# One recurrent layer's input built another way: norms, transposes and the mirrored reverse half

## The diff under test

The second norm is one power of `rowsq + eps2` (the constant factor goes into `g_lng2`), and stage 3 itself norms the rows into `r_rows`, which now holds all 64 batches, batch q beside batch q + 32. Stage 4 is 8 rounds of four full 128x128 transposes over four banks; both halves are copied out scaled and shifted as before, so partitions 0 to 63 hold batches 0 to 31 and 64 to 127 batches 32 to 63, the latter with time turned round. An input product is two products of 128 columns: one with `g_ih`, one with `g_ihs`, its halves of rows exchanged (loaded by DMA early), which reads time from the other end and writes its four steps turned round. The columns of the reverse direction's state are thus in the other order, and the store to `big2` puts them back. TensorE's set-up products for stage 7 move between the rounds, VectorE's copies of them before the last round, and the residual of the last groups is put behind the norms.

```diff
         def second_norm(i):
             first = (i - 2) * 4
-            q, r = part(rstd2, first, 4), part(rstd, first, 4)
-            for k in range(2):
-                if k == 0:
-                    pool.wait_ge(ln_rstd, i + (LN[2] - 1))
-                else:
-                    pool.wait_ge(r_n2, i * 5 - 9)
-                    pool.sem_inc(r_go, 1)
-                nc.gpsimd.tensor_tensor(q, part(rowsq, first, 4) if k == 0 else q, r, ALU.mult).then_inc(r_n2, 1)
-            pool.wait_ge(r_n2, i * 5 - 8)
-            pool.sem_inc(r_go, 1)
-            nc.gpsimd.tensor_tensor(q, q, eps[:, 0:1].to_broadcast([128, 4]), ALU.add).then_inc(r_n2, 1)
-            pool.wait_ge(r_n2, i * 5 - 7)
+            q = part(rstd2, first, 4)
+            pool.wait_ge(ln_var, i + (LN[2] + 1))
+            nc.gpsimd.tensor_tensor(q, part(rowsq, first, 4), eps2[:, 0:1].to_broadcast([128, 4]), ALU.add).then_inc(r_n2, 1)
+            pool.wait_ge(r_n2, i * 2 - 3)
             pool.sem_inc(r_go, 1)
             nc.gpsimd.tensor_tensor(q, q, half_neg[:, 0:1].to_broadcast([128, 4]), ALU.pow).then_inc(r_n2, 1)
-            pool.wait_ge(r_n2, i * 5 - 6)
+        def twice_normed(i, p):
+            first = (i - 2) * 4
+            pool.wait_ge(r_n2, i * 2 - 2)
             pool.sem_inc(r_go, 1)
-            nc.gpsimd.tensor_tensor(q, q, r, ALU.mult).then_inc(r_n2, 1)
+            nc.gpsimd.tensor_tensor(r_rows[:, bass.ds(first - 32 * p, 4), p, :], part(xc, first, 4),
+                                    part(rstd2, first, 4).unsqueeze(2).to_broadcast([128, 4, C]), ALU.mult).then_inc(r_dup, 1)
+        def once_normed(i):
+            first = (i - 2) * 4
+            pool.wait_ge(ln_rstd, i + (LN[2] - 1))
+            nc.gpsimd.tensor_tensor(r_x1, part(xc, first, 4), rstd_of(first, 4), ALU.mult).then_inc(r_x1_r, 1)
         def residual(i):
-            first = (i - 2) * 4
-            hp = part(h, first, 4)
-            nc.gpsimd.tensor_tensor(r_x1, part(xc, first, 4), rstd_of(first, 4), ALU.mult).then_inc(r_x1_r, 1)
+            hp = part(h, (i - 2) * 4, 4)
             pool.wait_ge(r_x1_r, i - 1)
             nc.gpsimd.tensor_tensor(hp, hp, r_x1, ALU.add).then_inc(r_res, 1)
             pool.wait_ge(r_res, i - 1)
             pool.sem_inc(r_go, 1)
             nc.gpsimd.tensor_tensor(hp, hp, c("g_bout").rearrange("p (b c) -> p b c", b=4), ALU.add).then_inc(r_bias, 1)
-        def slot(i, l):
+        def slot(i, l, p=1):
             a, b = job(i, l, 1), job(i, l, 2)
             if exists(b[0], 0):
...
                 rows_plus_1(*a)
             if exists(a[0], 0):
                 weights(*a)
+            last = isinstance(i, int) and i > N2
             if not l and exists(i, -2):
+                second_norm(i)
+                twice_normed(i, p)
+                if last:
+                    residual(i - 1)
                 rsqrt(pool, i + (LN[2] - 1), i * 4 - 8, 4)
-                second_norm(i)
             if l and exists(i, -2):
-                residual(i)
+                once_normed(i)
+                if last or not isinstance(i, int) or i < N2:
+                    residual(i)
         if start == 0:
             pool.wait_ge(f_dve, SETUP3)
             for l in range(2):
...
         elif start == 1:
             weights(0, 0, 1)
         else:
-            pipelined3(pool, slot)
+            for i in range(2):
+                for l in range(2):
+                    slot(i, l)
+            for p, ends in ((0, 10), (1, N2 - 1)):
+                with pool.Fori(10 if p else 2, ends) as i:
+                    for l in range(2):
+                        slot(i, l, p)
+            for i in (N2 - 1, N2, N2 + 1):
+                for l in range(2):
+                    slot(i, l)
...
-    xg = big1[:, :].rearrange("p (t b) -> p t b", b=B)
+    xg = big1[:, 0:32 * L].rearrange("p (t q) -> p t q", q=32)
     ys = big2[:, :].rearrange("p (t b) -> p t b", b=B)
     r_x1_r, r_res, r_bias, r_n2 = sem("4_normed"), sem("4_residual"), sem("6_bias_added"), sem("4_second_norm_steps")
     r_go = sem("4_step_seen")
     rstd2, r_x1 = sb("rstd2", [128, B]), squares[1][:, 256:512].rearrange("p (b c) -> p b c", b=4)
-    r_dup, r_t, r_xgf, r_xgr = sem("4_rows"), sem("4_rowsT"), sem("4_forward"), sem("4_reverse")
-    r_rows = [squares[k][:, 0:256].rearrange("p (b c) -> p b c", b=4) for k in range(2)]
+    r_dup, r_t, r_xgf, r_xgr, r_lng = sem("4_rows"), sem("4_rowsT"), sem("4_forward"), sem("4_reverse"), sem("4_scale")
+    r_rows = sb("r_rows", [128, 32, 2, C])
     NJ4 = B // 4
-    def stage4_pool(pool):
-        with pool.Fori(0, NJ4 // 2) as i:
-            for l in range(2):
-                n = i * 2 + (l + 1)
-                pool.wait_ge(r_t, n)
-                nc.gpsimd.tensor_tensor(r_rows[l], xc[:, bass.ds(i * 8 + 4 * l, 4), :], rstd2[:, bass.ds(i * 8 + 4 * l, 4)].unsqueeze(2).to_broadcast([128, 4, C]), ALU.mult).then_inc(r_dup, 1)
-    def stage4_pe(pe):
-        with pe.Fori(0, NJ4 // 2) as i:
-            for l in range(2):
-                n = i * 2 + (l + 1)
-                pe.wait_ge(r_dup, n)
-                pe.wait_ge(r_xgf, n)
-                pe.wait_ge(r_xgr, n)
-                for b in range(4):
-                    for d in range(2):
-                        to = T(l, 0)[64 * d:64 * d + 64, 128 * b:128 * b + 128]
-                        if b == 0 or d:
-                            m = nc.tensor.matmul(to, r_rows[l][:, b, :], eye, start=True, stop=True)
-                        else:
-                            nc.tensor.transpose(to, r_rows[l][:, b, :], eye)
-                m.then_inc(r_t, 1)
+    eps2, g_lng2 = sb("eps2", [128, 1]), sb("g_lng2", [128, 1])
+    g_ihs = sb("g_ih_exchanged", [128, 3 * 128])
+    def stage4_pe(pe, groups):
+        for g in groups:
+            pe.wait_ge(r_dup, 9 + g)
+            if g >= 4:
+                pe.wait_ge(r_xgf, g - 3)
+                pe.wait_ge(r_xgr, g - 3)
+            for k in range(4):
+                m = nc.tensor.transpose(T(1, g % 4)[:, 128 * k:128 * k + 128], r_rows[:, 4 * g + k, :, :].rearrange("p s c -> p (s c)"), eye)
+            m.then_inc(r_t, 1)
     def stage4_act(act):
-        with act.Fori(0, NJ4 // 2) as i:
-            for l in range(2):
-                act.wait_ge(r_t, i * 2 + (l + 3))
-                nc.scalar.activation(xg[0:64, :, bass.ds(i * 8 + 4 * l, 4)].rearrange("p t b -> p b t"),
-                                     T(l, 0)[0:64, :].rearrange("p (b t) -> p b t", b=4), ACT.Identity,
-                                     bias=c("g_lnb")[0:64], scale=c("g_lng")[0:64]).then_inc(r_xgf, 1)
-    def stage4_dve(v):
-        with v.Fori(0, NJ4 // 2) as i:
-            for l in range(2):
-                v.wait_ge(r_t, i * 2 + (l + 3))
-                nc.vector.tensor_scalar(xg[64:128, :, bass.ds(i * 8 + 4 * l, 4)].rearrange("p t b -> p b t"),
-                                        T(l, 0)[64:128, :].rearrange("p (b t) -> p b t", b=4)[:, :, ::-1],
-                                        c("g_lng")[64:128], c("g_lnb")[64:128], ALU.mult, ALU.add).then_inc(r_xgr, 1)
+        act.wait_ge(r_lng, 1)
+        for g in range(8):
+            act.wait_ge(r_t, g + 1)
+            nc.scalar.activation(xg[0:64, :, 4 * g:4 * g + 4].rearrange("p t q -> p q t"), T(1, g % 4)[0:64, :].rearrange("p (q t) -> p q t", q=4),
+                                 ACT.Identity, bias=c("g_lnb")[0:64], scale=g_lng2[0:64, 0:1]).then_inc(r_xgf, 1)
+    def stage4_dve(v, groups):
+        v.wait_ge(r_lng, 1)
+        for g in groups:
+            v.wait_ge(r_t, g + 1)
+            nc.vector.tensor_scalar(xg[64:128, :, 4 * g:4 * g + 4].rearrange("p t q -> p q t"),
+                                    T(1, g % 4)[64:128, :].rearrange("p (q t) -> p q t", q=4)[:, :, ::-1],
+                                    g_lng2[64:128, 0:1], c("g_lnb")[64:128], ALU.mult, ALU.add).then_inc(r_xgr, 1)
...
     def gru_x(gate, half, group, first):
-        w = 64 * GS // 2
-        nc.tensor.matmul(T(group, gate)[:, w * half:w * (half + 1)], c("g_ih", 128 * gate, 128 * gate + 128),
-                         big1[:, bass.ds(first * B + w * half, w)], start=(half == 0), stop=True, skip_group_check=True)
+        to = T(group, gate)[:, 256 * half:256 * half + 256].rearrange("c (t s q) -> c t s q", s=2, q=32)
+        for s in range(2):
+            at = first + 4 * half if s == 0 else (-1) * first + (L - 4 - 4 * half)
+            x = big1[:, bass.ds(at * 32, 128)].rearrange("c (t q) -> c t q", q=32)
+            w = c("g_ih", 128 * gate, 128 * gate + 128) if s == 0 else g_ihs[:, 128 * gate:128 * gate + 128]
+            nc.tensor.matmul(to[:, ::-1, 1, :] if s else to[:, :, 0, :], w, x, start=(half == 0 and s == 0), stop=True, skip_group_check=True)
     def gru_products(to, gate, state, start):
...
                 t = i * UN + st
                 pool.wait_ge(g_ar, t + 2)
                 nc.gpsimd.tensor_tensor(big2[0:64, bass.ds(t * B, B)], g_a[u][0:64, :], g_b[u][0:64, :], ALU.add)
```

(36 more changed lines are left out.)

## The computation

```python
# ... the sliced layer has just added its output to h
h = h + _L1_attn_ref(_layernorm(h, axis=-1), ...)   # _layernorm: no scale, no shift

def _L1_attn_ref(x, ln_g, ln_b, ...):
    residual = x                                    # the normed h, added back at the end
    xn = layer_norm(x, ln_g, ln_b)                  # normed a second time, with scale and shift
    fwd_out = gru_scan(xn, fwd_w_ih, fwd_w_hh, fwd_b_ih, fwd_b_hh)
    rev_out = gru_scan(xn[:, ::-1], rev_w_ih, rev_w_hh, rev_b_ih, rev_b_hh)[:, ::-1]
    g = sigmoid(concat([fwd_out, rev_out]) @ gate_w.T + gate_b)
    out = (g * fwd_out + (1 - g) * rev_out) @ out_w.T + out_b
    return out + residual

def step(h, xt):                                    # one step of gru_scan; xt = x @ w_ih.T + b_ih
    gh = h @ w_hh.T + b_hh
    r, z = sigmoid(xt_r + gh_r), sigmoid(xt_z + gh_z)
    n = tanh(xt_n + r * gh_n)
    return (1 - z) * n + z * h
```

## The kernel as it stood

| | us |
|---|---|
| median of 3 runs (lowest, highest) | 1445.36 (1444.94, 1449.97) |
| the profiled execution, its own time | 1446.92 |
| its span in the trace | 1445.0 |
| TensorE matmul busy (share of the span) | 1326.2 (92%) |
| VectorE busy | 881.7 (61%) |
| ScalarE busy | 862.0 (60%) |
| GpSimd busy | 613.0 (42%) |
| mean granted TensorE clock, 880 to 920 us | 0.71 of full speed |
| the same, 920 to 957 us | 0.50 |
| the same, 990 to 1220 us | 1.00 |

### Profiler output for the unedited kernel

The page is one execution under the profiler, slowest core; times in us unless marked ns, Lnnn a source line. Parts: engine busy times, 40 slices in busy tenths (PEclk is TensorE's granted clock), DMA queues, the critical chain, the costliest instruction groups (busy, mean ns, idle before and its releaser), DMA issues.

```text
span 1445.0 us, 43422 instructions
## 1 busy us (share of the span) xinstructions
PE 1326.2 (92%) x15780; PEld 874.8 (61%) x15780; DVE 881.7 (61%) x2815; ACT 862.0 (60%) x2649; POOL 613.0 (42%) x967
## 2 busy tenths in 40 slices
PE   6998997999999997999999996999999999969997
PEld 2446884555555554777777775456666665446665
DVE  3775774555655655787878874335555555646664
ACT  3984663888888885555455453345555555735553
POOL 5000113666666665365555655113232323225554
PEclk9997997999999999999999999569999999969999
DMA  7300000000000000000000000000000000000001
GB/s 218 83 1 0 1 1 1 2 0 0 0 0 0 0 0 2 2 2 0 0 0 0 0 0 2 0 0 2 0 0 0 0 0 1 0 1 15 13 12 22
DMA packets 10094, 13.79 MB, mean 10 GB/s; under 512 B 9136, under 2 KB 9136, under 8 KB 9520
## 3 DMA queue, kind: packets, MB, share of 16 engines
q1 hardware_dynamic: 10032, 12.95, 3.6%
HBM read 10.85 MB, written 2.10 MB: 9 GB/s over the span
## 4 chain that ended last, share of the span: by engine, by line
PE 60%; issue 15%; DVE 10%; POOL 9%; ACT 5%; POOLq 1%; DMA 1%; DVEq 0%; ACTq 0%; SPq 0%
PE bank L1322 7%; POOL big L527 6%; PE bank L1659 5%; PE bank L1677 4%; PE bank L145 4%; PE bank L1316 4%; PE bank L1281 3%; PE bank L1011 3%; PE bank L1346 2%; PE bank L1038 2%; PE bank L324 2%; PE bank L1424 2%; PE bank L1079 2%; PE bank L1003 1%; PE bank L164 1%
## 5 line engine op out<-in xcount | busy, mean ns | idle before, releaser
L527 POOL TENSOR_TENSOR big<-big 128x512 f32<-128x512 f32 x128 | 132.9, 1039 | 82.8 <-DVE big L729 82.8
L1394 POOL TENSOR_TENSOR big<-g_a,g_b 64x64 f32 x128 | 40.0, 313 | 189.7 <-DVE g_a L1384 189.7
L933 POOL TENSOR_TENSOR big<-big 128x512 f32<-128x512 f32 x64 | 65.6, 1045 | 111.7 <-DVE big L1187 111.7
L634 PEld LDWEIGHTS bank<-cst,big 128*128 128x128 f32 x512 | 56.8, 141 | 72.5 <-issue 61.0
L691 ACT ACTIVATE big<-big 128x128 f32<-128x128 f32 x256 | 99.4, 392 | 1.2 <-DVE big L741 1.2
L1713 ACT ACTIVATE big<-bank 128x512 f32<-128x512 f32 x128 | 66.2, 603 | 51.9 <-PE bank L1659 51.9
L1580 POOL TENSOR_TENSOR big<-big 128x512 f32<-128x512 f32 x48 | 61.0, 1270 | 76.2 <-DVE big L1783 73.6
L588 PE MATMUL bank<-big 32*128 32x512 f32 x256 | 76.9, 652 | 17.3 <-POOL big L521 9.8
L1361 ACT ACTIVATE g_r<-bank,g_bias 128x64 f32<-128x64 f32 x128 | 40.1, 313 | 87.4 <-PE bank L1322 87.3
L691 ACT ACTIVATE big<-bank,big 128x128 f32<-128x128 f32 x256 | 90.6, 375 | 0.3 <-DVE big L737 0.3
L1375 DVE SCALAR_TENSOR_TENSOR g_t<-bank,cst,g_r 128x64 f32<-128x64 f32 x128 | 36.2, 283 | 85.8 <-ACT g_r L1361 85.8
(11 more groups left out here) (271 smaller groups left out, 3648.8 us busy)
## 6 DMA issues: line engine op xcount, KB each, us to landing
big<-x_dram SPq DMA_DIRECT2D x12, 512.0 KB, 8.1
cst<-consts_dram SPq DMA_DIRECT2D x1, 3364.5 KB, 22.5
out_dram<-h SPq DMA_DIRECT2D x8, 256.0 KB, 2.6
cst<-consts_dram SPq DMA_DIRECT2D x3, 256.0 KB
cst<-consts_dram SPq DMA_DIRECT2D x1, 279.5 KB, 3.0
a_proj_padded<-consts_dram SPq DMA_DIRECT2D x8, 2.0 KB
cst<-consts_dram SPq DMA_DIRECT2D x8, 2.0 KB
cst<-consts_dram SPq DMA_DIRECT2D x2, 4.0 KB
```

The costliest lines, as they stand in the source:

```text
L527: nc.gpsimd.tensor_tensor(P, P, a_rs[t % 4].unsqueeze(2).to_broadcast([128, 4, 128]), ALU.mult).then_inc(a_n_r, 1)
L634: m = nc.tensor.transpose(bank(4)[:, 128 * k:128 * (k + 1)], a_P[tb % 4][:, 128 * k:128 * (k + 1)], eye)
```

## Timing with the edit

Change in run time: -3.6%.

| | before | after |
|---|---|---|
| median of four runs, us (lowest, highest) | 1445.15 (1443.95, 1449.97) | 1393.13 (1391.66, 1395.61) |
| ratio of the times, 95% interval | | 0.9636 (0.961 to 0.9662) |
| span of the profiled execution, us | 1445.0 | 1390.7 |

The account below looks back on a forecast made before the run. VectorE's eight copies were to set the end of stage 4, on the recurrence's path. From 1445.4 us, minus 53 for the earlier start, plus 4 in the steps and 1 in the opening products, gave about 1397 us, range 1389 to 1411.

Parts of the forecast that it names:

- The end of stage 4: Stage 4: VectorE, free at 893.9 us, ends its eight copies of 1.15 us at about 904.8; stage 5 starts 53 us earlier.
- The price of the split input product: Recurrence steps: 90 products at 0.65 us against 0.53, at most about 11 us more; part counted as slack, 4 expected.
- the strongest way to the other side: Recurrence steps: mirrored product does not stream, 0.6 us more in each of 90, about 1447 us; slower had chance 0.02.
- The opening products: Input products ahead of the first step, 4.58 us before: they become 24 records, about 1 us more.

## Review

### Why the prediction was right, and where its terms were off

**The main cause.** Stage 4, which makes the recurrence's input, and the opening products, its first input products ahead of the first step, went from 71.2 to 18.5 us, which is the whole 52 us. Before, the recurrence waited for 11.5 us in which GpSimd finished norms and residuals, and then for sixteen rounds in which TensorE, busy 53.7 of 55.2 us at a granted clock of 0.50, was the bound. After, TensorE's 32 full transposes are 5.1 us of work beside the copies, GpSimd's last rows are ready in time, and VectorE's eight copies set the end (0.92 us each in a row). Of this gain, 23 us lie in the clock: with the wait of the old kernel filled by products that nobody reads, its unchanged rounds ran at 1.00 and took 33.6 us, and the kernel took 1424.92 us (one run of four took 1444.18, and was not traced). The other 30 us are work taken off the path. Undone one at a time in the new kernel, and counted in stage 4 and the opening of one trace each, half-width products cost 14.0 us (about half of it clock again, by an estimate), rows normed behind stage 3 cost 9.3 and copies without the mirrored layout 5.0. By the medians the three kernels took 10.4, 7.2 and 2.6 us more than the new one's 1393.13, and the last of these is not clear of noise. The three overlap, and need not add up.

**The end of stage 4: right.** The prediction let VectorE's copies set the end, and stage 5 start 53 us earlier. It reckoned 13.5 us from the last write of `h` (891.27) to the end of the last copy (904.8); the trace has 893.76 to 906.57, 12.8. Inside, two errors met: copies took 0.92 us in a row and not 1.15 (7 in 6.42), and VectorE stood idle 0.8 us before the copies for stage 7 (903.25 to 904.02), which the prediction had put back to back.

**The price of the split input product: too high.** Four us were set aside for the steps, from four 128-column records at 0.16 us (0.65 in all) against 0.53 for the whole product. That is the step that failed: the steps took 0.5 us more, and of the 4 us by which the forecast was too high, 3.5 lie here. In a timeline of one step of the kernel after, the product with the exchanged weights follows the first, and the product that nobody reads follows both:

```profile
950.47 0.49 PE L1321 MATMUL bank<-big,cst 128*128 x2
...
950.79 0.39 PE L1321 MATMUL bank<-big,g_ih_exchanged 128*128 x2
...
951.01 0.60 PE L1350 MATMUL bank<-cst 128*128 128x256 f32 x2
...
951.54 0.32 PEld L1326 LDWEIGHTS bank<-g_b,cst 128*64 128x64 f32 x8 [0.33 <-DVE g_b L1386]
```

From 950.47 to 951.01 the four records hold TensorE for 0.54 us, as the two did for 0.53, and the next loads wait for `g_b` as long as before (0.33). The two prices were not measured alike. The 0.16 us is busy time of another stage's records, mostly in groups of four, and the end of such a group lies beside the product that follows: at 405.46 us of the kernel before, a group was busy for 0.60 us, and the next product started 0.52 us after it. The whole product's 0.53 us ran from start to start; its busy time was 0.70 us. Whole or split, the recurrence's 128 steps take 266.0 to 266.5 us in the traces of all six kernels. So the strongest way to the other side, a mirrored product that does not stream, is ruled out too: computed address and turned-round write cost nothing that shows.

**The opening products: the right size for the wrong reason.** One us was added for 24 records in place of 12, and the trace has 0.9 more. But at a granted clock of 1.00 whole products took 2.83 us (the old kernel with its gap filled, and the new one without the mirrored layout) and split ones 2.92 (the new one with half-width products). The split costs 0.1 us; the rest of the 5.46 us is the clock, at 0.50, after TensorE had waited 3.64 us for VectorE's last copy (to 906.82). Some 2.5 us are still left there.

**What was not named: the clock.** The prediction never spoke of the granted clock, though it was 0.50 in the old rounds. It came out right since the end of the new stage hangs on VectorE's copies, and a copy takes as long at either level of TensorE's clock: sixteen kept VectorE busy for 18.43 us in the old rounds at 0.50, and for 18.54 in the same rounds at 1.00. But there was luck in it. With the rows normed behind stage 3, eight full transposes at 0.50 took 2.17 us, 1.09 for a round of four, which is longer than a copy's 0.92; in the new kernel TensorE ran at 1.00 while VectorE made its seven copies in a row, and the prediction had no reason to count on that.

### What to carry to other kernels

Look at the granted clock of a stage before pricing its products: a stage of short products at half clock behind an idle gap may owe much of its time to the gap (here 21.6 of 55.2 us), and a few products in the gap (here ten, none of them read) can buy it back for two lines (here in three runs of four; the fourth was as slow as before, and was not traced). When a stage's bound is to go, reckon the new end from the engine that is next in line, with copies at their pace in a row; and take what a product holds the engine for from start to start, not as busy time: split in two with a weight load each, the input product here held TensorE for 0.54 us in place of 0.53.

### What the runs showed of the hardware

The same sixteen rounds held whichever clock they began with: 55 us at 0.50 after 6.5 us in which TensorE stood idle, 33.6 us at 1.00 when ten products of 384 columns led into them. Being busy did not bring the clock back in the first case (53.73 of 55.18 us). In the new kernel with half-width products four such rounds also ran at 0.50, for 14 us, with only 0.39 us of waiting ahead of them (the end of stage 3, where TensorE works in short bursts, already showed 0.70), and the clock was at 1.00 behind the set-up products of 512 columns that followed. Nor is a wait's length alone the cause: ahead of the opening products TensorE waited 3.64 us in the new kernel and 3.54 in the one without the mirrored layout, and these ran at 0.50 in the first and at 1.00 in the second. Runs of one program seem to differ in this too: with half-width products the mean granted clock was 0.975 in one run (1395.87 us) and 0.963 to 0.967 in the other three (1403.33 to 1405.87), though where in the run it differed was not traced. What tells such cases apart was not tried.

The Trainium skill, "TensorE: Matmul & The Clock Gate", Part 1, says that "the default state is throttled, and activity releases the throttle". By that alone the old rounds would have regained their clock, and stage 4 would have been some 20 us shorter than it was (an estimate: 55.2 us against the 33.6 at 1.00); the trace does not agree, and the measurement decides. That the clock was at 0.50 after an idle wait does agree, in the old rounds and in the new kernel's opening products; the kernel without the mirrored layout kept 1.00 after a wait of about the same length.

A transpose of 128x128 in fp32 is one record and a plain product two; 32 full transposes did with 5.1 us of TensorE (at 0.73 to 1.00) what 208 half-width records did with 53.7 at half clock, or 32.2 at full.
